# Query, key and value projections as five f32r products of rounded and remaining parts, in place of two f32 products

## The chip, the cores and the metric

One core of one Trainium2 chip runs the whole program. The metric is the device time of one execution in microseconds (us); the lower the better. TensorE (PE in the rows, PEld its weight loads), VectorE (DVE), ScalarE (ACT), GpSimd (POOL) and SyncE (SP, here the queue that issues most DMAs) run side by side and meet at semaphores.

## What is computed

32 images and texts. Each gives 274 tokens of 192 numbers: one class token, 196 patches (an embedding of 768 inputs) and 77 text tokens. Then one attention layer and one mixture of experts, each with a residual:

```
h = concat(patches @ W + b + pos, txt)
n = layernorm(h)
q, k, v = rope(n @ Wq + bq), rope(n @ Wk + bk), n @ Wv + bv        # the change is here
h = h + softmax(causal(q k^T / 4)) v @ Wo + bo                     # 12 heads of 16
n2 = layernorm(h); route each token by softmax(n2 @ Wsc), softmax(n2 @ Wsu)
h = h + common expert (4) + unique expert (4) for the tokens that the common one drops
```

All of it is float32.

## The kernel before

**Two stages.** `attention` (some 50 to 950 us) makes everything up to the routing, and writes the tokens sorted by expert to memory. `experts` (some 960 to 1420 us) runs the experts over tiles of 256 tokens. The change touches `attention` and the constants alone.

**Turns.** The attention stage is a software pipeline of turns t (`for t in map(Turn, range(TURNS))`, lines 612, 749, 870 and 1095, one loop on each engine). In one turn up to six images are at work: `t.new` is embedded, `t.pre` (one older) is projected and rotated, `t.mid` gets the maxima of its scores, `t.at` its softmax weights, `t.fin` its attention output, `t.end` its second norm and routing. 32 images make turns 0 to 36, with some more for the last sorting. An image has two full tiles of 128 tokens; the 18 tokens left over of four images share one further tile, the tail, which goes through once in four turns (`t.tail[k]`).

**Order.** Each engine does its steps in the order in which they are written, so a step that waits holds all behind it. TensorE's order in a turn (lines 612 to 712): M0 (`maxs`, L555), PV1 and PV2 (L594), first half of the embedding E0 (L502), S0 (`scores`, L582), the transposes X of the normed tokens (`turn_tokens`, L511), E1, M1, then V0 and QK0 (`project`, L518 and L519), S1, UT0 and UT1 (L609), QK1, M2, X2, V1, PV0, the tail's transposes XTt, the tail maxima T (`maxs_tail`, L565 and L569), AT, RT, the tail's QKt, the turned heads KQ0 and KQ1 (L544), MT (L701), S2, the tail's Vt, KQ2, WO.

**Banks.** Four PSUM banks serve all small products by turns (`STEADY`, `GEN`), each with a filled and an emptied count. The other four (`R`) hold one round at a time, in the order M0, S0, M1, S1, M2, T, S2 (`ROUNDS`): S1 may start when VectorE has read M1's bank with L976, T when it has read M2's, and M2 when ScalarE's exponentials of S1 (L738) are done (`fill_round`, line 487). T also needs GpSimd's copy of the tail's heads (L902).

**The projections.** The normed tokens `xn` are scaled by VectorE in two pieces of 192 columns (lines 1157 and 1158), turned by TensorE in four transposes of 96 rows (L511) and copied by ScalarE to `xnT` (L729, one copy of 96 x 512). `xnT` and `w_qkv` hold 96 inputs twice, with the bias in a row of ones. `project` then makes two f32 products for a tile, 192 columns for V and 384 for query and key together. VectorE rotates query and key (`rotate`, L1011 and L1012) and GpSimd adds the halves (L861).

**VectorE's order** in a turn (lines 1095 to 1221): WO added to h (L1102), maxima of M0 (L974, L976, L978), statistics, E0 added (L1124), `xn2` scaled (L990, four pieces of 128), E1 added (L1139), statistics, maxima of M1, QK0 rotated, `xn` scaled (L990), the attention output divided (L1017, L1019), QK1 rotated, maxima of M2, maxima of T (L1184), small routing work.

**ScalarE's order**: Usb, exponentials of S0 (L738), copy of X (L729), copy of V0, exponentials of S1, and so on.

**The start.** All constants and the first inputs are DMAs of SyncE's queue (lines 390 to 411). VectorE waits for all of them (line 936) before the turns.

**The experts** already use the form of product that the change brings: weights and tokens each as a rounded part in f32r and the remainder, five products (L1605), with the parts made by ScalarE copies into f32r (L1678, L1685) and VectorE subtractions (L1758, L1760, L1767).

## Time and profile before

| | |
|---|---|
| median of 3 runs | 1409.46 us (1408.58 to 1412.17) |
| profiled execution | 1421.76 us, its span 1420.0 us |
| TensorE busy | 1228.3 us (86%), 12722 matmul instructions |
| VectorE busy | 907.5 us (64%) |
| GpSimd busy | 623.2 us (44%) |
| ScalarE busy | 557.0 us (39%) |
| granted TensorE clock, mean | 0.930 of full speed |

The span runs from the first to the last instruction. A busy share is an average over stages with different limits; what counts for the change is the middle of the attention stage, where turns take 25 to 29 us each, and the start. An f32 product shows as two matmul instructions. The records of neighbouring instructions on an engine overlap by some 0.1 us, so that the distance from start to start is what one costs.

### The profile page before, as it was taken

Reading aid. Unit: us, or ns where it says so; the run is one execution under the profiler, and the core shown is the slowest. Engines: PE = TensorE matmul, PEld = TensorE weight load, DVE = VectorE, ACT = ScalarE, POOL = GpSimd, SP = SyncE. Lnnn points to the kernel's source line nnn. Section 1 sums busy time; section 2 is a strip of 40 time slices with the busy share of each in tenths; the row PEclk is TensorE's granted clock in tenths of the full one; section 3 lists DMA queues with packets and bytes.
Section 4 is the critical chain, followed back from the end, with each engine's and each line's share of the span. In section 5 each row is a group of like instructions: output and inputs, shape, how many; then the busy total and the mean of one; then the engine's idle time right before and its main releaser. Section 6 shows DMA issues by size and latency. Waiting matters only on the chain.

```text
span 1420.0 us, 33305 instructions
## 1 busy us (share of the span) xinstructions
PE 1228.3 (86%) x12722; PEld 1047.9 (74%) x12722; DVE 907.5 (64%) x2064; ACT 557.0 (39%) x959; POOL 623.2 (44%) x996
## 2 busy tenths in 40 slices
PE   1488999999999999999999999746998999996774
PEld 1366777777777777777777777645998999996774
DVE  2366677678778778678678677556987555543331
ACT  0113444443434433443443444413544455553330
POOL 3113333333453453453453453532632777644563
PEclk7689999999999999999999999856999999998887
DMA  3200211211332322331232231347875788885440
GB/s 115 85 20 20 61 55 39 68 54 58 101 112 58 110 100 62 100 111 61 94 115 63 89 100 44 121 152 294 283 262 172 239 281 263 269 267 196 160 131 19
DMA packets 84230, 177.73 MB, mean 125 GB/s; under 512 B 16370, under 2 KB 57594, under 8 KB 84070
## 3 DMA queue, kind: packets, MB, share of 16 engines
q1 hardware_dynamic: 70406, 146.73, 32.1%
q0 software_dynamic: 13664, 28.84, 5.7%
q8 instruction: 104, 1.70, 0.5%
q14 instruction: 56, 0.46, 0.1%
HBM read 128.96 MB, written 50.38 MB: 126 GB/s over the span
## 4 chain that ended last, share of the span: by engine, by line
PE 37%; DVE 22%; issue 12%; POOL 11%; ACT 5%; DMA 4%; SPq 1%; POOLq 0%; DVEq 0%; ACTq 0%
PE y_ps L1616 10%; PE h_ps L1605 7%; DVE capped L974 4%; ACT PT L738 3%; POOL sorted_d L226 3%; PE round_banks L582 3%; DVE xn L990 3%; POOL PT L852 3%; PE gen L502 2%; DVE nm L978 2%; PE round_banks L555 2%; PE gen L544 2%; PE gen L511 2%; DVE nm L976 2%; DMA X<-rows_d,gid 2%
## 5 line engine op out<-in xcount | busy, mean ns | idle before, releaser
L738 ACT ACTIVATE PT<-round_banks 128x1752 f32<-128x1752 f32 x96 | 156.6, 1631 | 176.5 <-PE round_banks L582 176.5
L852 POOL TENSOR_SCALAR_AFFINE_SELECT PT<-PT 128x512 f32<-128x512 f32 x192 | 117.7, 637 | 209.9 <-ACT PT L738 209.4
L1616 PE MATMUL y_ps<-W,Gl 128*128 128x192 f32 x1056 | 192.8, 339 | 6.1 <-issue 6.1
L1616 PEld LDWEIGHTS y_ps<-W,Gl 128*128 128x128 f32 x1056 | 183.2, 200 | 6.4 <-issue 6.4
L1698 ACT ACTIVATE Gl<-h_ps,W 128x256 f32<-128x256 f32 x264 | 116.2, 474 | 178.2 <-PE h_ps L1605 170.1
L1605 PE MATMUL h_ps<-XH,Wh 128*128 128x256 f32 x528 | 151.0, 303 | 4.6 <-DVE Wl L1767 2.9
L502 PE MATMUL gen<-w_emb,xT 128*128 128x192 f32 (+1 forms) x768 | 144.1, 340 | 7.7 <-DMA ident<-in_ident_dram 7.7
L1605 PE MATMUL h_ps<-XH,Wl 128*128 128x256 f32 x528 | 143.2, 291 | 0.0
L974 DVE TENSOR_TENSOR capped<-round_banks,masks_f 128x1024 f32<-128x1024 f32 x96 | 116.3, 1212 | 34.6 <-PE round_banks L555 34.2
L1521 POOL DMA_INDIRECT out_dram<-Y,sid x88 | 91.7, 1042 | 100.7 <-DVE Y L1787 76.7
L502 PEld LDWEIGHTS gen<-w_emb,xT 128*128 128x128 f32 (+1 forms) x768 | 120.6, 173 | 16.0 <-DMA ident<-in_ident_dram 7.7
L582 PEld LDWEIGHTS round_banks<-QKT 32*128 32x128 f32 x2304 | 94.8, 187 | 46.1 <-DVE nm L976 26.2
L582 PE MATMUL round_banks<-QKT 32*128 32x146 f32 (+2 forms) x2304 | 109.4, 317 | 11.1 <-DVE nm L976 9.3
L1767 DVE TENSOR_TENSOR Wl<-W,Wh 128x768 fp32r<-128x768 f32 x88 | 84.2, 958 | 52.7 <-ACT Wh L1678 49.8
L978 DVE TENSOR_REDUCE nm<-capped 128x8 f32<-128x1024 f32 x96 | 116.1, 1209 | 0.0
L555 PEld LDWEIGHTS round_banks<-QKT 32*128 32x128 f32 x1536 | 72.8, 189 | 56.5 <-issue 31.7
L555 PE MATMUL round_banks<-QKT 32*128 32x256 f32 (+1 forms) x1536 | 92.4, 355 | 22.9 <-ACT QKT L746 19.4
L1605 PEld LDWEIGHTS h_ps<-XH,Wh 128*128 128x128 f32 x528 | 106.2, 201 | 5.2 <-DVE Wl L1767 3.2
L1605 PEld LDWEIGHTS h_ps<-XH,Wl 128*128 128x128 f32 x528 | 106.2, 201 | 0.0
L861 POOL TENSOR_TENSOR rr<-ropeA,ropeB 128x384 f32<-128x384 f32 x64 | 66.1, 1033 | 88.0 <-DVE ropeB L1012 88.0
L990 DVE TENSOR_SCALAR xn<-h,mv,rstd 128x128 f32<-128x128 f32 (+1 forms) x192 | 84.0, 494 | 31.7 <-POOL rstd L845 23.5
L226 POOL DMA_INDIRECT sorted_d<-stage,pos x72 | 75.5, 1049 | 45.0 <-DMA stage<-rows_d 30.5
(268 smaller groups left out, 2460.7 us busy)
## 6 DMA issues: line engine op xcount, KB each, us to landing
W<-in_experts_dram SPq DMA_DIRECT2D x44, 771.0 KB, 5.2
W<-in_experts_dram SPq DMA_DIRECT2D x44, 672.0 KB
xT<-in_xT_dram SPq DMA_DIRECT2D x32, 591.0 KB, 4.3
X<-sorted_d SPq DMA_DIRECT2D x38, 450.0 KB, 5.8
stage<-rows_d SPq DMA_DIRECT2D x64, 224.0 KB
rows_d<-xn SPq DMA_DIRECT2D x32, 256.0 KB, 3.1
rows_d<-h SPq DMA_DIRECT2D x32, 192.0 KB, 2.6
out_dram<-h SPq DMA_DIRECT2D x32, 192.0 KB, 3.7
```

What stands on the lines that cost most here:

```text
L226: pool.indirect_dma_start(sorted_d[:, :], bass.IndirectOffsetOnAxis(K.pos[:, 0, c:c + 1], 0), row, None, bounds_check=NX * RN - 1, oob_is_ ...
L502: mm = pe.matmul(g[0:m, 0:D], xT[b % 2][:, c, cols], w_emb[:, c, :], start=(c == 0), stop=(c == EC - 1))
L555: mm = pe.matmul(R[:, i, at:at + (k + 1) * P], q[rows, j, tok(k)], q[rows, JG + j, 0:(k + 1) * P], start=True, stop=True, skip_group_check ...
L582: mm = pe.matmul(R[:, i, at:at + n], q[rows, JG + j, klo:klo + P], q[rows, j, qlo:qlo + n], start=True, stop=True, skip_group_check=True)
L738: act.activation(PT[(JG * b + j) % 2][:], R[:, :, 0:438], ACT.Exp, scale=SCALE).then_inc(exps, 1)
L852: pool.affine_select(x[:, :, at:at + P], x[:, :, at:at + P], [[0, GH], [1, P]], ALU.is_ge, 0.0, base=0, channel_multiplier=-1)
L974: dve.tensor_tensor(capped[:], blocks[:, :, 0:3:2, :], masks[:].rearrange("p (a b k) -> p a b k", a=1, b=1).broadcast_to([P, GH, 2, P]), A ...
L978: dve.tensor_reduce(x[:, :, 0:3:2], capped[:], AX.X, ALU.max, negate=True).then_inc(capped_read, 1)
L990: return dve.tensor_scalar(dst, src, mv[:, which, k, 0:1], rstd[:, which, k:k + 1], ALU.subtract, ALU.mult)
L1605: mm = pe.matmul(h_ps[f % 3][:, 0:ROWS], w[t.par][:, cols], x, start=(k == 0), stop=(k == len(products) - 1))
L1616: mm = pe.matmul(y_ps[t.par][:, k * D:(k + 1) * D], Gl[t.par][:, f, k * P:(k + 1) * P], W[t.i][:, W2O + f * D:W2O + (f + 1) * D], start=(f ...
L1698: act.activation(Gl[t.par][:, f, :], h_ps[f % 3][:, 0:ROWS], ACT.Gelu, bias=W[t.i][:, B1O + f:B1O + f + 1]).then_inc(g_ready, 1)
```

## The change

Tokens and weights are each split into a rounded f32r part and the remainder. The 192 inputs are laid out as 128 and 64: `xn` is scaled in the form of 256 columns (columns 128 to 191 twice), turned in four transposes of 128 rows; `xn_high` holds the rounded parts, with the upper 64 rows of its second half overwritten by the remainder; `xn_low` is the remainder of the first 128; `xn_rest` the rounded last 64 with two rows of ones for the bias. The weights have parts to match (`wq_high`, `wq_low`, `wq_pair`, `wq_rest`), made at the start from three loads in place of one, with ScalarE copies and VectorE subtractions in the PT buffers. `project_in` makes five f32r products in place of two f32 ones. ScalarE copies X in two instructions (`copy_high`), and VectorE makes the two remainders (`lower`), for X between scaling `xn2` and taking E1, for the tail after the maxima of M2.

```diff
+REST = D - P + 2
-        w_qkv = sb("w_qkv", [KC + 1, 2, 3 * D])
+        wq_high = sb("wq_high", [P, 3 * D], F32R)
+        wq_low = sb("wq_low", [P, 3 * D], F32R)
+        wq_pair = sb("wq_pair", [P, 3 * D], F32R)
+        wq_rest = sb("wq_rest", [REST, 3 * D], F32R)
...
-        xn = sb("xn", [P, 2, D])
-        xnT = sb("xnT", [KC + 1, 2, 2 * P])
+        xn = sb("xn", [P, 2, DX])
+        xn_high = sb("xn_high", [P, 2, 2 * P], F32R)
+        xn_low = sb("xn_low", [P, 2 * P], F32R)
+        xn_rest = sb("xn_rest", [REST, 2 * P], F32R)
...
+                    sp.dma_start(wq[0][:, 0:3 * D], A["wq_a"]).then_inc(wq_in, 16)
+                    sp.dma_start(wq[0][:, 3 * D:6 * D], A["wq_b"]).then_inc(wq_in, 16)
+                    sp.dma_start(wq[0][0:REST, 6 * D:9 * D], A["wq_e"]).then_inc(wq_in, 16)
...
+            def turn_pairs(use, i, src, tiles):
+
+                g = fill(use, i)
+                for c in range(2):
+                    for k in range(tiles):
+                        x = src[:, k, c * P:(c + 1) * P] if tiles > 1 else src[:, c * P:(c + 1) * P]
+                        mm = pe.transpose(g[:, (c * tiles + k) * P:(c * tiles + k + 1) * P], x, ident[:])
+                filled(use, i, mm)
+
+            def project_in(use, i, high, low, rest, k, cols):
+
+                g = fill(use, i)
+                o = g[:, 0:cols.stop - cols.start]
+                pe.matmul(o, high[:, 0, tok(k)], wq_high[:, cols], start=True, stop=False)
+                pe.matmul(o, low[:, tok(k)], wq_high[:, cols], start=False, stop=False)
+                pe.matmul(o, high[:, 0, tok(k)], wq_low[:, cols], start=False, stop=False)
+                pe.matmul(o, high[:, 1, tok(k)], wq_pair[:, cols], start=False, stop=False)
+                filled(use, i, pe.matmul(o, rest[:, tok(k)], wq_rest[:, cols], start=False, stop=True))
...
-                    project("V0", t.pre, xnT, w_qkv, 0, slice(2 * D, 3 * D))
-                    project("QK0", t.pre, xnT, w_qkv, 0, slice(0, 2 * D))
+                    project_in("V0", t.pre, xn_high, xn_low, xn_rest, 0, slice(2 * D, 3 * D))
+                    project_in("QK0", t.pre, xn_high, xn_low, xn_rest, 0, slice(0, 2 * D))
...
+            for x in (xn_rest[D - P:REST, 0:P], xn_rest[D - P:REST, P:2 * P], xnt_rest[D - P:REST, :]):
+                act.activation(x, K.ones[D - P:REST, :], ACT.Copy)
+            act.wait_ge(wq_in, 48)
+            act.activation(wq_high[:], wq[0][:, 0:3 * D], ACT.Copy)
+            act.activation(wq_pair[:], wq[0][:, 3 * D:6 * D], ACT.Copy).then_inc(wq_ready, 1)
+            act.activation(wq[1].bitcast(F32R)[0:REST, 0:3 * D], wq[0][0:REST, 6 * D:9 * D], ACT.Copy).then_inc(wq_rounded, 1)
+            act.wait_ge(wq_ready, 2)
+            act.activation(wq_rest[D - P:D - P + 1, :], wq[1][D - P:D - P + 1, 0:3 * D], ACT.Copy).then_inc(wq_ready, 1)
...
+            def copy_high(use, i, high, rest, tiles, done):
+
+                g = take(use, i)
+                act.activation(high[:], g[:, 0:2 * tiles * P].rearrange("p (c t) -> p c t", c=2), ACT.Copy)
+                act.activation(rest[0:D - P, :], g[0:D - P, tiles * P:2 * tiles * P], ACT.Copy).then_inc(done, 1)
...
-                    copy_tokens("X", t.pre, xnT, 2)
+                    copy_high("X", t.pre, xn_high, xn_rest, 2, xh_ready)
...
+            dve.wait_ge(wq_rounded, 1)
+            dve.tensor_tensor(wq_low[:], wq[0][:, 0:3 * D], wq_high[:], ALU.subtract)
+            dve.tensor_tensor(wq_rest[:], wq[0][0:REST, 6 * D:9 * D], wq[1][0:REST, 0:3 * D], ALU.subtract).then_inc(wq_ready, 1)
...
-                scale(LN1T, 0, xnt[:], ht[g % 4][:]).then_inc(xnt_ready, 1)
+                scale_twice(LN1T, 0, xnt[:], ht[g % 4][:]).then_inc(xnt_ready, 1)
+
+            def lower(use, i, high, low, tiles, ready):
+
+                dve.wait_ge(ready, i + 1)
+                g, n, half = G[bank(use, i)], tiles * P, slice(D - P, P)
+                dve.tensor_tensor(low[:], g[:, 0:n], high[:, 0, :], ALU.subtract)
+                emptied(use, i, dve.tensor_tensor(high[half, 1, :], g[half, n:2 * n], high[half, 1, :], ALU.subtract))
...
                     scale_twice(LN2, 1, xn2[b % 2][:, 1, :], h[b % 8][:, 1, :]).then_inc(xn2_ready, 1)
+                if t.pre is not None:
+                    lower("X", t.pre, xn_high, xn_low, 2, xh_ready)
                 if t.new is not None:
...
-                    scale(LN1, 0, xn[:, 0, :], h[b % 8][:, 0, :])
-                    scale(LN1, 1, xn[:, 1, :], h[b % 8][:, 1, :]).then_inc(xn_ready, 1)
+                    scale_twice(LN1, 0, xn[:, 0, :], h[b % 8][:, 0, :])
+                    scale_twice(LN1, 1, xn[:, 1, :], h[b % 8][:, 1, :]).then_inc(xn_ready, 1)
...
                     reduce_max(t.mid, 2)
+                if t.tail[0] is not None:
+                    lower("XTt", t.tail[0], xnt_high, xnt_low, 1, xht_ready)
```

QK1, V1, QKt and Vt change as V0 and QK0 do, and the tail's buffers (`xnt_...`) as the others.

## Rows read from the trace of the kernel before

**Rows 1.** The page: busy time, share of the span, instructions of each engine.
```profile
PE 1228.3 (86%) x12722; PEld 1047.9 (74%) x12722; DVE 907.5 (64%) x2064; ACT 557.0 (39%) x959; POOL 623.2 (44%) x996
```
**Rows 2.** Waits of TensorE, 100 to 880 us: total us, times, longest.
```profile
PE round_banks L582 <- DVE nm L976: 6.7, 10, 0.9
PE round_banks L565 <- DVE nm L976: 5.7, 12, 0.9
PE round_banks L565 <- POOL QKT L902: 4.1, 10, 0.4
```
**Rows 3.** Waits of VectorE, 100 to 880 us.
```profile
DVE h L1102 <- PE gen L527: 76.3, 22, 4.9
DVE h L1139 <- PE gen L502: 32.4, 23, 3.2
```
**Rows 4.** Timeline of TensorE: start, us, work [idle before, what ended it].
```profile
497.72 0.94 PE L555 MATMUL round_banks<-QKT 32*128 32x256 f32 x16
...
499.99 0.81 PE L519 MATMUL gen<-w_qkv,xnT 96*128 96x384 f32 x2
500.75 1.12 PE L582 MATMUL round_banks<-QKT 32*128 32x274 f32 x24
...
503.90 0.94 PE L555 MATMUL round_banks<-QKT 32*128 32x256 f32 x16
...
507.88 0.32 PE L565 MATMUL round_banks<-tmask,identb 128*96 128x18 bf16 x4 [0.38 <-POOL QKT L902]
```
**Rows 5.** Timeline of VectorE, the same turn.
```profile
495.46 1.17 DVE L990 TENSOR_SCALAR xn<-h,mv,rstd 128x128 f32<-128x128 f32 x4 [0.78 <-POOL rstd L845]
497.83 0.35 DVE L1139 TENSOR_TENSOR h<-gen,base 69x192 f32<-69x192 f32 x1 [1.20 <-PE gen L502]
...
500.01 0.68 DVE L976 TENSOR_REDUCE nm<-round_banks 128x4 f32<-128x512 f32 x1
...
502.67 1.34 DVE L990 TENSOR_SCALAR xn<-h,mv,rstd 128x192 f32<-128x192 f32 x2
...
507.05 0.68 DVE L976 TENSOR_REDUCE nm<-round_banks 128x4 f32<-128x512 f32 x1
```
**Rows 6.** Timeline of ScalarE, the same turn.
```profile
496.86 0.58 ACT L729 ACTIVATE xnT<-gen 96x512 f32<-96x512 f32 x1
...
501.94 1.63 ACT L738 ACTIVATE PT<-round_banks 128x1752 f32<-128x1752 f32 x1 [2.07 <-PE round_banks L582]
```
**Rows 7.** Timeline of GpSimd, the same turn.
```profile
502.83 1.06 POOL L861 TENSOR_TENSOR rr<-ropeA,ropeB 128x384 f32<-128x384 f32 x1 [2.11 <-DVE ropeB L1012]
...
507.51 0.27 POOL L902 COPY QKT<-QKTt 128x108 f32<-128x108 f32 x1
```
**Rows 8.** Timeline of VectorE in a turn with a tail.
```profile
442.01 1.90 DVE L990 TENSOR_SCALAR xn<-h,mv,rstd 128x128 f32<-128x128 f32 x4 [1.01 <-POOL rstd L845]
```
**Rows 9.** Chain that ended last, expert stage: start, us, what.
```profile
1159.66 3.92 PE y_ps L1616 x24
1163.58 3.60 PE h_ps L1605 x30
```
**Rows 10.** Instructions on tile XH, expert stage: duration ns min/median/max.
```profile
L1758 DVE TENSOR_TENSOR XL<-xt_ps,XH x44: 414/424/426, 970.9 to 1381.7; 128x256 fp32r<-128x256 f32 x44
L1760 DVE TENSOR_TENSOR XH<-xt_ps,XH x44: 427/428/428, 971.3 to 1382.1; 64x256 fp32r<-64x256 f32 x44
```
**Rows 11.** Instructions on tile Wh, expert stage.
```profile
L1767 DVE TENSOR_TENSOR Wl<-W,Wh x88: 948/958/1035, 967.5 to 1382.6; 128x768 fp32r<-128x768 f32 x88
```
**Rows 12.** Windows: stretch and length, engines' busy us, clock, DMA share, GB/s.
```profile
12.00:20.00 8.00, 1.97 (x12) 1.41 (x10) 0.00 (x0) 0.00 (x0) 0.91 (x7) 0.92 0.70 230
20.00:31.00 11.00, 0.00 (x0) 0.00 (x0) 0.00 (x0) 0.00 (x0) 0.00 (x0) 0.50 0.06 26
```
**Rows 13.** DMA issues: size of one.
```profile
w_qkv<-in_w_qkv_dram SPq DMA_DIRECT2D x1, 436.5 KB
```
**Rows 14.** Timeline of VectorE at the start.
```profile
45.52 0.18 DVE L937 CAST tmask<-tmask_f 128x18 bf16<-128x18 f32 x1 [33.52 <-DMA before<-in_before_dram]
```

More of the change, by code:

```diff
@@ L399, in _ @@
                     load_txt(2)
-                    for dst, src in loads[3:]:
+                    for dst, src in loads[2:]:
                         sp.dma_start(dst[:], A[src]).then_inc(consts_in, 16)
@@ L642, in _ @@
                 if t.pre is not None:
-                    project("QK1", t.pre, xnT, w_qkv, 1, slice(0, 2 * D))
+                    project_in("QK1", t.pre, xn_high, xn_low, xn_rest, 1, slice(0, 2 * D))
                 if t.tail[1] is not None:
@@ L689, in _ @@
                     have("XTt", t.tail[0])
-                    project("QKt", t.tail[0], xntT, w_qkv, 0, slice(0, 2 * D))
+                    project_in("QKt", t.tail[0], xnt_high, xnt_low, xnt_rest, 0, slice(0, 2 * D))
                 if t.tail[9] is not None:
@@ L704, in _ @@
                 if t.tail[0] is not None:
-                    project("Vt", t.tail[0], xntT, w_qkv, 0, slice(2 * D, 3 * D))
+                    project_in("Vt", t.tail[0], xnt_high, xnt_low, xnt_rest, 0, slice(2 * D, 3 * D))
                 if t.pre is not None:
@@ L1920, in build @@
     return nc
-IN_NAMES = ["xT", "txt", "ident", "masks", "tmask", "cosw", "sinw", "base", "biasb", "w_emb", "w_qkv", "w_o", "w_r", "rconsts", "before", "experts"]
+IN_NAMES = ["xT", "txt", "ident", "masks", "tmask", "cosw", "sinw", "base", "biasb", "w_emb", "wq_a", "wq_b", "wq_e", "w_o", "w_r", "rconsts", "before", "experts"]
 def layout(I):
```

30 lines of the change are left out of this document (19 added, 11 removed).

## The prediction, as put on record before the changed kernel was run

> **What bounds the kernel now.** I read the page first, then who waits for whom in the attention stage, then one turn engine by engine, then the start. The page has TensorE busy for 1228.3 us of 1420.0 and VectorE for 907.5 [rows 1]: that speaks for TensorE as the bound, and for a change that shortens its work. The waits say more. Between 100 and 880 us, some 30 turns, TensorE stood before its second scores round (L582) for VectorE's maximum ten times, before the tail maxima (L565) for VectorE twelve times and for GpSimd's copy ten times, 16.5 us in all [rows 2]. So in 22 of 30 turns the tail maxima start when VectorE or GpSimd says so, by a small margin. VectorE has its own idle time in two places: before WO is added to h (76.3 us in 22 waits) and before the second embed half is taken (32.4 us in 23) [rows 3].
>
> One turn shows how these fit. TensorE's 16 matmuls M1 start at 497.72; V0 and QK0 follow; QK0's last product starts at 499.99 and takes 0.65, so TensorE is ready at 500.64. S1 starts at 500.75 [rows 4]. It needs M1's bank read by VectorE: from 497.83 (E1 taken) VectorE works without an idle mark up to that step, which starts at 500.01 and takes 0.68. The same step in M2 starts at 507.05 and gives the bank back at 507.7 [rows 5]. The tail maxima then start at 507.88, after 0.38 us of idle, which GpSimd's copy of 507.51 ended; VectorE's release at 507.7 would have held them nearly as long [rows 4, 5, 7]. In the middle of a turn, from E1 to M2, TensorE and VectorE are level: neither has 0.4 us to spare. VectorE's idle time lies outside that stretch.
>
> **The change part by part.** *TensorE.* An f32 product of 192 columns costs two instructions, and 24 of them take 3.92 us: 0.163 each, 0.327 per product. An f32r product of 256 columns, weights included, is one, and 30 take 3.60: 0.120 [rows 9]. QK now: two products of 384 columns, 2 x 0.653 = 1.31 (QK0's last, from 499.99, leaves 0.11 before S1 at 500.75 [rows 4]). After: five. With 1.5 times the columns each costs 0.180 at most, less if part of the 0.120 is fixed; I take 0.173: 0.87, so 0.44 less, twice a turn. V now: 2 x 0.327 = 0.65. After, 192 columns in f32r, which no row shows: 0.09 (0.75 of 0.120) to 0.327 (the f32 price of the same width) per product, thus 0.45 to 1.63. I take 0.60, the 256-column price unreduced, since the weight load of 128 columns stays the same and that row has both its type and its stationary shape. TensorE's own work so falls by 2 x 0.44 + 2 x 0.05 = 0.98 a turn; at the high end of V it grows by 1.1. The transposes keep their number (four), with 128 rows out in place of 96.
>
> *ScalarE.* The X copy keeps its 512 columns (0.58 at 496.86 [rows 6]) and gets a second one of 64 x 256. Between that row and the 1.63 of 1752 columns lies a slope of 0.85 ns a column, so 256 take some 0.36. It stands behind the exponentials of S0, so X is read no earlier than 496.86.
>
> *VectorE, first addition.* Before it takes E1, it now waits for both X copies and makes two subtractions. The same pair exists in the expert stage: 0.424 and 0.428 by their medians [rows 10], start to start about 0.43, 0.80 for both until the next can begin. High copy starts 496.86, the rest copy lands 0.50 + 0.36 later at 497.72, the subtractions end at about 498.6. E1 began at 497.83 and now begins at 498.56: +0.73. Its idle time before E1 hides the wait for ScalarE, but not the subtractions. TensorE needs them too before V0; M1 ends at about 498.58, so V0 stands 0.1 at most.
>
> From E1 to M1's release VectorE has no gap [rows 5], so S1 starts 0.73 later. TensorE would be ready 0.4 earlier with the cheap V, 0.54 later with the dear one: both are inside 0.73, so V0 and QK0 are hidden either way. QK1's 0.44 runs into the next gate: M2 needs the exponentials of S1, which started at 501.94 and took 1.63 [rows 6], so free at 503.6, against 503.90 [rows 4]. Of the 0.44 only 0.3 counts.
>
> *VectorE, second addition.* xn is scaled in four pieces of 128 columns instead of two of 192. Two took 1.34 at 502.67 with GpSimd adding the rotated halves beside it from 502.83 [rows 5, 7]; four took 1.17 without company [rows 5] and 1.90 with it [rows 8]. So 0 to +0.56; company is the rule at this place, and I take +0.5. It comes before QK1 is rotated, before M2 and before GpSimd's second addition.
>
> *Where these meet.* VectorE reaches M2's release 0.73 + 0.5 = 1.23 late: 508.9. GpSimd's chain follows QK1 and is inside that. TensorE, ready at 507.5 before, is ready at 507.5 + 0.73 - 0.3 - 0.05 = 507.9, or at 508.9 with the dear V. The tail maxima start at about 508.95 to 509.0 instead of 507.88: **+1.1 a turn, and the same for both prices of V.** Behind them TensorE's own work runs to the end of the turn, so nothing is won back. VectorE's free time before WO moves along with it.
>
> *Turns with a tail* (one in four). VectorE is already late there (four pieces without a wait for E1 [rows 8]), so it pays the subtractions alone, 0.80, plus 0.5, plus 0.3 for the tail's scale in halves: 1.6 at the tail maxima. The tail's own subtractions (half as many columns, about 0.5) lie beside TensorE's AT and RT transposes and products. QKt then gives 0.44 back: +1.15. Vt's price lies beside ScalarE's exponentials and four small copies, up to +0.3.
>
> Sum: 28 turns (4 to 31) have all parts: 28 x 1.1 = 30.8. Turns 1 to 3 and 32 have fewer: 4 x 0.9 = 3.6. Together +34.4.
>
> *The start.* The first 50 us wait for constants. From 20 to 31 us the DMA moves 26 GB/s at a share of 0.06, one sixteenth, against 230 GB/s from 12 to 20 [rows 12]: one of the 16 engines works. The one large tensor with an odd count of partitions, 97, is w_qkv, 436.5 KB [rows 13], and at 26 GB/s it takes 17.2 us. It is replaced by two of 128 partitions (2 x 288 KB, 2.6 us at 230 GB/s) and one of 66 partitions, 148.5 KB: 5.8 us if it goes by one engine as 97 do, 0.6 if it spreads as 128 do. The constants, now in at 45.5 [rows 14], come 8.8 to 14.0 earlier; I take 12, since no row tells which of the two 66 is like. Against that stand, behind them, the splits of the weights: ScalarE three copies of 576 columns at 0.64 by the slope above (1.9) and four small ones (0.8), VectorE two subtractions at 0.75 of 0.958 (1.4) [rows 11]; ScalarE's table load happens once in either kernel. With the first tail's extra copy and subtractions (0.9) that is 5.0. Net -7 (-4 to -9).
>
> The Trainium skill, "DMA: Bandwidth & Descriptors", section "Why a DMA increments its semaphore by 16 and not by 1", has the number of engines as the largest up to 16 that divides the outer dimension: 1 for 97, and by it 11 for 66. By that rule the start would be near the -9 end. The trace agrees for 97 (26 GB/s); no row has 66.
>
> 34.4 - 7 = 27.4. The profiled execution took 1421.76 us (span 1420.0), the median of the runs is 1409.46; the steps are waits of the same kind in both, so I add them to the median: **1437 us**.
>
> **The rivals.** (a) *TensorE is the bound and VectorE's additions fall into its 109 us of idle time.* For it: 86% against 64% busy, and the idle time stands right before E1. Then 0.98 a turn and 0.12 for tails come off: -1.1 x 32 = -35, with the start 1367. Against it: 22 of 30 turns gated. Partly so, if the margins in the eight other turns are larger than I think, it ends around 1385 to 1405. Chance 0.11. (b) *VectorE and TensorE share the loss*, ScalarE's copy lands earlier and xn costs nothing more (its low bound): 0.4 a turn, 13 - 9 = +4, 1413. Chance 0.06. (c) *V at 192 columns costs 0.327 a product or more and shows*: then TensorE is level with VectorE at each gate, every jitter counts, and 0.3 to 0.8 a turn more come on: +10 to +26, 1447 to 1463. For it: no row shows f32r narrower than 256. It decides only from about 0.3 a product on, since up to there the 1.1 covers it. Chance 0.17. (d) *f32r brings nothing here*, every product at its f32 price: QK 3.27 and V 1.63, +5.9 a turn, near 1590. The expert rows speak against it; 0.01. (e) The forecast, VectorE paces the middle of the turn: 1428 to 1446, chance 0.65. The spread of the start is inside all of them.
>
> **How the numbers follow.** Forecast (e), 1437. About 0.3%, 4.2 us, is what a measurement of this kernel can tell from no change. Faster holds (a) and a little of (b): 0.12; same is the middle of (b): 0.05; slower the rest: 0.83. The range takes (b), (e), nearly all of (c) and the mild end of (a): 1402 to 1462, which leaves about 0.12 out.
>
> **What would show it.** In the changed profile: E1 taken about 0.7 us later after the X transposes; xn's scaling four pieces of 1.8 to 1.9; the wait of L565 for VectorE grown to some 1 us in nearly every turn if V is cheap, and hardly any wait but the same turn length if it is dear; turns some 1.1 longer; constants in at 31 to 37 us. Start-to-start times of the new products show V's price directly. The forecast is wrong if VectorE's chain between E1 and M2 has slack that I took for work, or if TensorE's waits at L582 and L565 stay where they were.

## The result and the profile after

The change makes the kernel slower: 1467.52 us, median of ten runs (1459.94 to 1471.93), against 1412.69 for ten of the kernel before (1402.33 to 1421.74). The ratio is 1.038, 95% interval 1.035 to 1.042. The profiled execution has a span of 1466.6 us against 1420.0, so the traces differ by 46.6 us; the profiled execution of before was itself 9 us above its median, hence the 54.8 between the medians.

The changed kernel's lines: M `maxs` L588, S `scores` L615, tail maxima T L598 and L602, products L541 to L545, turned heads L577; ScalarE's two X copies L776 and L777; VectorE's subtractions L1063 and L1064, scaling L1041, maxima L1025, L1027 and L1029, divisions L1075 and L1077, E1 L1199, WO added L1160.

The page after, busy times (against [rows 1]):

```profile
PE 1217.1 (83%) x12866; PEld 1068.7 (73%) x12866; DVE 962.5 (66%) x2216; ACT 569.5 (39%) x1006; POOL 623.5 (43%) x996
```

TensorE works 11 us less and VectorE 55 us more. Who waits for whom, TensorE after, 100 to 900 us (total us, times, longest; against [rows 2]):

```profile
PE round_banks L615 <- DVE nm L1027: 33.4, 28, 1.2
PE round_banks L598 <- DVE nm L1027: 23.0, 20, 1.9
...
PE gen L577 <- DVE att L1077: 8.7, 7, 1.7
PE gen L541 <- DVE xn_high L1064: 6.0, 6, 1.0
PE gen L541 <- DVE att L1077: 5.2, 9, 0.6
```

VectorE's maximum held S1 6.7 us in ten turns; it now holds it 33.4 us in 28. The tail maxima's wait for it went from 5.7 to 23.0. GpSimd's copy no longer ends a wait. The largest sum before is not in [rows 2]: M0 stood 17.8 us in 29 waits for ScalarE's copy of the turned heads, and stands 12.7 in 19 now, so it has no part in the loss. VectorE itself still has idle time outside the middle of the turn (against [rows 3]):

```profile
DVE h L1160 <- PE gen L560: 83.8, 21, 6.5
...
DVE xn_low L1063 <- ACT xn_rest L777: 27.3, 22, 3.1
```

The same turn as in [rows 4], now from 518.31 to 544.89. Timeline of TensorE after, from M1:

```profile
527.10 0.94 PE L588 MATMUL round_banks<-QKT 32*128 32x256 f32 x16
528.02 0.36 PE L541 MATMUL gen<-wq_high,xn_high 128*128 128x192 f32 x1
528.22 0.27 PE L542 MATMUL gen<-wq_high,xn_low 128*128 128x192 f32 x1
528.33 0.28 PE L543 MATMUL gen<-wq_low,xn_high 128*128 128x192 f32 x1
...
528.66 0.36 PE L541 MATMUL gen<-wq_high,xn_high 128*128 128x384 f32 x1
528.87 0.34 PE L542 MATMUL gen<-wq_high,xn_low 128*128 128x384 f32 x1
529.04 0.34 PE L543 MATMUL gen<-wq_low,xn_high 128*128 128x384 f32 x1
...
530.93 1.12 PE L615 MATMUL round_banks<-QKT 32*128 32x274 f32 x24 [1.20 <-DVE nm L1027]
...
538.52 0.32 PE L598 MATMUL round_banks<-tmask,identb 128*96 128x18 bf16 x4 [1.04 <-DVE nm L1027]
```

From M1's start to S1 it was 3.03 us and is 3.83; to the tail maxima 10.16 and now 11.42. The five products of V take 0.64 (528.02 to 528.66), the first 0.20 and the others 0.11 each; those of QK take 0.21 for the first and some 0.175 for each other, 0.91 together. Timeline of VectorE after, same turn (against [rows 5]):

```profile
527.10 0.42 DVE L1063 TENSOR_TENSOR xn_low<-gen,xn_high 128x256 fp32r<-128x256 f32 x1 [1.11 <-ACT xn_rest L777]
527.54 0.43 DVE L1064 TENSOR_TENSOR xn_high<-gen,xn_high 64x256 fp32r<-64x256 f32 x1
528.00 0.35 DVE L1199 TENSOR_TENSOR h<-gen,base 69x192 f32<-69x192 f32 x1
...
530.19 0.68 DVE L1027 TENSOR_REDUCE nm<-round_banks 128x4 f32<-128x512 f32 x1
...
532.84 1.80 DVE L1041 TENSOR_SCALAR xn<-h,mv,rstd 128x128 f32<-128x128 f32 x4
...
537.69 0.68 DVE L1027 TENSOR_REDUCE nm<-round_banks 128x4 f32<-128x512 f32 x1
```

It has no idle mark between the subtractions and M2's maximum. ScalarE after (against [rows 6]): from the start of the X copy to E1 it was 0.97 and is 1.78.

```profile
526.22 0.59 ACT L776 ACTIVATE xn_high<-gen 128x512 fp32r<-128x512 f32 x1
526.70 0.37 ACT L777 ACTIVATE xn_rest<-gen 64x256 fp32r<-64x256 f32 x1
```

**The length of turns.** I take a turn from one WO addition to the next. Four follow one another: the turn after one with a tail, two more without, and the one with the tail. At full clock they took 26.2, 25.3, 28.3 and 26.2 us; they now take 27.0, 26.6, 29.8 and 28.0, so 106.0 became 111.4. I call these the clean lengths. Not all turns have them. Windows of the profile after, one per turn (stretch, length, busy us of PE, PEld, DVE, ACT, POOL; granted clock, DMA share, GB/s): the turns at 167.75, 404.98 and 518.31 are of the second kind, those at 257.50 and 491.26 of the first:

```profile
167.75:199.37 31.62, 27.68 (x315) 22.94 (x315) 20.20 (x41) 10.79 (x17) 9.36 (x19) 0.84 0.15 43
...
257.50:287.20 29.70, 26.11 (x323) 21.49 (x321) 21.41 (x47) 12.50 (x22) 8.99 (x19) 0.94 0.17 52
...
404.98:434.75 29.77, 26.95 (x319) 22.73 (x320) 20.05 (x44) 10.79 (x17) 12.99 (x24) 0.89 0.29 92
...
491.26:518.31 27.05, 24.62 (x323) 20.44 (x321) 20.63 (x46) 11.90 (x20) 12.03 (x23) 1.00 0.33 108
518.31:544.89 26.58, 23.72 (x315) 19.71 (x315) 20.01 (x44) 10.43 (x17) 12.10 (x23) 1.00 0.31 102
```

The second kind takes 26.6 us at a mean clock of 1.00, 29.8 at 0.89 and 31.6 at 0.84. In the first 26 turns after the fifth WO addition, 11 have a clock under 1.00; in the kernel before, 2. The first of these turns in finer windows:

```profile
178.00:183.00 5.00, 3.80 (x43) 3.24 (x41) 4.97 (x11) 1.78 (x2) 1.49 (x3) 1.00 0.00 0
183.00:188.00 5.00, 3.37 (x50) 2.41 (x49) 4.93 (x11) 1.50 (x4) 3.06 (x6) 1.00 0.00 0
188.00:193.00 5.00, 4.39 (x42) 3.50 (x43) 3.13 (x5) 0.59 (x1) 0.03 (x1) 0.50 0.02 3
193.00:197.00 4.00, 4.00 (x35) 3.42 (x34) 0.00 (x0) 1.61 (x4) 0.00 (x0) 0.50 0.00 1
```

From 178 to 188 us TensorE is busy 7.2 of 10 us, since it waits for VectorE three times:

```profile
180.36 1.12 PE L615 MATMUL round_banks<-QKT 32*128 32x274 f32 x24 [1.20 <-DVE nm L1027]
...
185.32 0.36 PE L541 MATMUL gen<-wq_high,xn_high 128*128 128x192 f32 x1 [0.58 <-DVE att L1077]
...
188.60 0.46 PE L598 MATMUL round_banks<-tmask,identb 128*96 128x18 bf16 x4 [1.58 <-DVE nm L1027]
```

Then the granted clock is 0.50, which is 1.2 GHz in place of 2.4, for all of the 9 us that follow, in which TensorE is busy nearly all the time. Such waits do not always end so: the turns at 404.98 and 518.31 have the same two waits, 1.20 before S1 and 1.04 before the tail maxima, and the first has a clock of 0.89, the second of 1.00.

**The start.** DMA from 8 to 48 us, in slices of one us: the busy share of 16 engines in tenths, then GB/s. The kernel before:

```profile
DMA  0000589789410000000000002100000000896559
GB/s 23 25 28 28 101 313 272 272 343 288 184 70 23 28 23 28 28 23 28 28 28 23 28 28 80 31 21 21 21 25 26 25 25 25 141 400 175 161 168 374
```

The kernel after:

```profile
DMA  9999950021000000018955590000000478300000
GB/s 295 295 378 397 442 226 28 25 84 29 21 22 22 25 25 25 26 52 200 389 153 172 196 351 0 0 0 0 0 0 0 38 203 344 93 25 11 0 0 0
```

The stretch at some 25 GB/s lasts 22 us before and 11 after. VectorE has the constants at 29.35 in place of 45.52 [rows 14], 16.2 earlier:

```profile
29.35 0.18 DVE L985 CAST tmask<-tmask_f 128x18 bf16<-128x18 f32 x1 [16.94 <-DMA before<-in_before_dram]
```

**The account of the 46.6 us**, from starts of the same instructions in both traces: the first tail is scaled at 38.02 in place of 50.19 (-12.2); the WO addition of the fifth turn at 138.25 in place of 144.98 (so +5.4 up to there); from it to the last one 847.86 in place of 789.04 (+58.8); from there to the end of the span -5.4, nearly all of it in the experts, which the change does not touch. It is no chance of one trace: from the first copy of `Wh` to the end of the span the six traces with f32 projections take 453.8 to 457.9 us, and the nine with the full f32r computation 444.5 to 453.3. No run here shows why. Of the 58.8, the 26 turns in front make +34.5 by their clean lengths and +21.9 by what they are above these (25.2 us after, 3.4 before); the last five add 2.4.

### The profile page after: what moved, and what is told of

Same layout as the page of the kernel before. It is cut to its first block, busy times and chain, and to the rows that moved or that the text cites. A ratio compares the mean times of both kernels' runs of the same rounds, so it can differ in the third digit from the quotient of the medians.

```text
span 1466.6 us, 33793 instructions
## 1 busy us (share of the span) xinstructions
PE 1217.1 (83%) x12866; PEld 1068.7 (73%) x12866; DVE 962.5 (66%) x2216; ACT 569.5 (39%) x1006; POOL 623.5 (43%) x996
## 3 DMA queue, kind: packets, MB, share of 16 engines
q8 instruction: 105, 1.72, 0.5%
## 4 chain that ended last, share of the span: by engine, by line
PE 39%; DVE 29%; issue 9%; ACT 6%; DMA 6%; POOL 5%; SPq 4%; DVEq 0%; POOLq 0%; ACTq 0%
PE y_ps L1678 9%; PE h_ps L1667 6%; DVE xn L1041 5%; DVE capped L1025 5%; ACT PT L786 4%; PE round_banks L615 4%; DVE nm L1029 3%; PE gen L516 3%; PE gen L577 3%; PE gen L627 3%; PE round_banks L588 2%; DVE ropeA L1069 2%; DMA X<-rows_d,gid 2%; DVE nm L1027 1%; DMA stage<-rows_d 1%
## 5 line engine op out<-in xcount | busy, mean ns | idle before, releaser
L900 POOL TENSOR_SCALAR_AFFINE_SELECT PT<-PT 128x512 f32<-128x512 f32 x192 | 117.4, 635 | 231.9 <-ACT PT L786 231.4
L615 PEld LDWEIGHTS round_banks<-QKT 32*128 32x128 f32 x2304 | 101.3, 200 | 70.4 <-DVE nm L1027 46.3
L1667 PE MATMUL h_ps<-XH,Wh 128*128 128x256 f32 x528 | 148.0, 298 | 4.5 <-DVE Wl L1829 2.9
L615 PE MATMUL round_banks<-QKT 32*128 32x146 f32 (+2 forms) x2304 | 117.5, 334 | 40.3 <-DVE nm L1027 37.5
L1025 DVE TENSOR_TENSOR capped<-round_banks,masks_f 128x1024 f32<-128x1024 f32 x96 | 116.3, 1211 | 29.8 <-PE round_banks L588 29.8
L1041 DVE TENSOR_SCALAR xn<-h,mv,rstd 128x128 f32<-128x128 f32 x256 | 105.8, 475 | 31.8 <-POOL rstd L893 23.7
L1029 DVE TENSOR_REDUCE nm<-capped 128x8 f32<-128x1024 f32 x96 | 116.1, 1209 | 0.0
L909 POOL TENSOR_TENSOR rr<-ropeA,ropeB 128x384 f32<-128x384 f32 x64 | 65.3, 1020 | 113.9 <-DVE ropeB L1070 111.4
L588 PE MATMUL round_banks<-QKT 32*128 32x256 f32 (+1 forms) x1536 | 93.0, 357 | 20.6 <-ACT QKT L794 14.9
L588 PEld LDWEIGHTS round_banks<-QKT 32*128 32x128 f32 x1536 | 72.9, 189 | 48.7 <-issue 29.5
```

Of the source, the lines that this page charges most:

```text
L588: mm = pe.matmul(R[:, i, at:at + (k + 1) * P], q[rows, j, tok(k)], q[rows, JG + j, 0:(k + 1) * P], start=True, stop=True, skip_group_check ...
L615: mm = pe.matmul(R[:, i, at:at + n], q[rows, JG + j, klo:klo + P], q[rows, j, qlo:qlo + n], start=True, stop=True, skip_group_check=True)
L900: pool.affine_select(x[:, :, at:at + P], x[:, :, at:at + P], [[0, GH], [1, P]], ALU.is_ge, 0.0, base=0, channel_multiplier=-1)
L1025: dve.tensor_tensor(capped[:], blocks[:, :, 0:3:2, :], masks[:].rearrange("p (a b k) -> p a b k", a=1, b=1).broadcast_to([P, GH, 2, P]), A ...
L1029: dve.tensor_reduce(x[:, :, 0:3:2], capped[:], AX.X, ALU.max, negate=True).then_inc(capped_read, 1)
L1041: return dve.tensor_scalar(dst, src, mv[:, which, k, 0:1], rstd[:, which, k:k + 1], ALU.subtract, ALU.mult)
```

## The experiments

Theory A: VectorE's unbroken stretch from E1 to M2's maximum paces the turn, and TensorE's cheaper products bring nothing; A also says, from run 1 on, that the rest of the loss is TensorE at half clock behind longer waits, which run 7 tests. Theory B: the loss comes from TensorE, its ten narrow products or its transposes of 128 rows.

**1. VectorE's additions on the kernel before.** The f32 products stay; ScalarE's second copy, the two subtractions (into buffers that nobody reads) and the scaling in four pieces come on.

```diff
+                    copy_both("X", t.pre, xnT, 2, xh_ready)
...
+                    lower("X", t.pre, xnT, 2, xh_ready)
...
-                    scale(LN1, 0, xn[:, 0, :], h[b % 8][:, 0, :])
+                    scale_twice(LN1, 0, xn[:, 0, :], h[b % 8][:, 0, :])
```

> The kernel before with its f32 products, to which only VectorE's and ScalarE's additions of the change are put: xn scaled in four pieces, the second copy, and the two subtractions (into spare buffers that nobody reads), for X and for the tail. Theory A (VectorE sets the pace between E1 and the tail maxima, and TensorE's longer waits there let its granted clock fall): 31 turns x 1.3 = +40 from the pace; TensorE has 0.98 us a turn more to do than in the changed kernel, so it waits less and part of the 20 us or so of clock loss stays away: 1450 to 1475. Theory B (the f32r products are what costs, by their rate or by what they do to the clock; VectorE's additions fall into idle time): 1410 to 1420.

Measured: 1471.8 us, ratio 1.042 (1.037 to 1.047); the clean turns sum to 111.7 us in fours (27.3, 26.5, 29.8, 28.1). The loss is there without a single f32r product in the projections. TensorE's waits in it, 100 to 900 us:

```profile
PE round_banks L569 <- DVE nm L985: 20.8, 21, 1.9
PE round_banks L586 <- DVE nm L985: 20.0, 29, 0.7
```

S1 waits in 29 turns, up to 0.7 each and not 1.2, since the f32 products fill part of the time. The clock of its 31 turns is 0.98, not 0.95, and they take 837.7 us in place of 847.9: the dearer products lose nothing per turn (111.7 against 111.4 in fours), and the clock is higher. The whole kernel is no faster for it, since it keeps the late constants of the kernel before.

**2. The products alone.** From the changed kernel, the subtractions are taken out and `xn` is scaled in two pieces, ScalarE repeating columns 128 to 191. It leaves out the remainders of the tokens (ones stand in their place), which changes the routing too: the experts run over 48 tiles in place of 44.

```diff
-                    lower("X", t.pre, xn_high, xn_low, 2, xh_ready)
...
-                    scale_twice(LN1, 0, xn[:, 0, :], h[b % 8][:, 0, :])
+                    scale(LN1, 0, xn[:, 0, 0:D], h[b % 8][:, 0, :])
...
+                    act.activation(xn[:, :, D:DX], xn[:, :, P:D], ACT.Copy).then_inc(xn_twice, 1)
```

> The changed kernel without the two subtractions (the low parts of the tokens are constant ones, so that remainders of the tokens are left out of the result), and with xn scaled by VectorE in two pieces of 192, ScalarE doubling the last 64 columns. The five f32r products stay. Theory A: VectorE's time between E1 and M2 is what it was before, so the turns are as long as before; TensorE's saved 0.98 us turns into waits; the start gives -10: 1395 to 1408, more if those waits lower the clock. Theory B: 1445 to 1470, as the changed kernel. If TensorE were the bound (a third view), its 0.98 would come off each turn: near 1365.

Measured: 1451.96, ratio 1.029 (1.023 to 1.034), which misses the expectation, because its experts take 501.4 us of the span against 456.6 before (from the first copy of Wh, 947.3 and 963.4, to the end). The attention stage can be compared: 785.3 us for the 31 turns (789.0 before), clean turns 105.6 in fours (106.0). All the f32r products, the transposes of 128 rows and ScalarE's second copy cost the turn nothing and bring 0.4 us in four turns. B falls.

**3. Only the subtractions out** (same omission, again 48 tiles), and **4. only the two pieces** (all of the computation stays).

> The changed kernel without the two subtractions alone (the low parts of the tokens are constant ones, so that remainders of the tokens are left out of the result). Theory A: 31 x 0.8 = 25 off for the pace and some 5 to 15 for the clock: 1427 to 1440. Theory B: within 5 of 1467.

> The changed kernel with VectorE scaling xn in two pieces of 192 as before, and ScalarE writing the second copy of the last 64 columns in one instruction. Theory A: 31 x 0.46 = 14 off and some clock: 1440 to 1453. Theory B: within 5 of 1467.

Measured: 1483.8 (1.053, 1.048 to 1.059) and 1433.0 (1.016, 1.011 to 1.020). Both lie outside the ranges that I gave, 44 us above and 7 under. In the first the experts take 494.5 us, so again the attention stage counts. The 31 turns: 847.9 with both additions, 820.9 without the subtractions, 817.0 without the four pieces, 785.3 without either. Clean fours: 111.4, 108.7, 109.0, 105.6 (in the 108.7 the third kind is taken from the two turns at full clock, 29.7; four later ones took 30.2 to 30.3 at 0.94). So the additions take 27 to 36 us each, depending on whether the other is there, and they are about equal, where I had the subtractions at 0.73 and the pieces at 0.5. In clean fours taking out the one gives back 2.7 and the other 2.4, both together 5.8.

**5. X transposed and copied before S0 and its exponentials**, so that the subtractions fall into VectorE's idle time before E1, and **6. the same with two pieces.** The full computation in both.

```diff
-                if t.at is not None:
-                    scores(t.at, 0)
                 if t.pre is not None:
                     pe.wait_ge(xn_ready, t.pre + 1)
                     turn_pairs("X", t.pre, xn, 2)
+                if t.at is not None:
+                    scores(t.at, 0)
```

> The changed kernel with two steps exchanged: TensorE turns X before S0 instead of after, and ScalarE copies X before the exponentials of S0. The copies are then done some 1.1 us earlier than now, while VectorE still scales xn2, and its two subtractions fall into its idle time before E1. Theory A: the 0.8 us a turn is hidden, 25 off and some clock: 1427 to 1442. If not the place of the subtractions but their number is what costs: within 5 of 1467. Against it, the exponentials of S0 come 0.5 later, which GpSimd's masks may feel.

> The exchange of x_first and the two pieces of two_pieces together; the whole result is computed. Theory A: VectorE's stretch between E1 and M2 is as long as before the change, the start gives -10, QKt 0.44 in one turn of four: 1392 to 1408, faster than either kernel. If TensorE's waits lower its clock by themselves even then: up to 1420.

Measured: 1442.8 (1.023, 1.018 to 1.028) and 1413.6 (1.001, 0.998 to 1.004). Both lie above what I expected from theory A, by 1 and 6 us; for the second I had written up to 1420 in case the waits lower the clock even then. The clean fours are 109.1 and some 107, the 31 turns 828.1 and 802.9, against 106.0 and 789.0 in the kernel before: with the subtractions in idle time and the pieces undone the f32r products are still no faster than the f32 ones. Of the 13.9 us that the 31 turns of the second take over those of before, 5.6 are longer clean turns, 3.5 stand above the clean lengths (7 of the 26 turns in front are under a clock of 1.00, 2 before), and 4.8 are in the last five.

**7. Products made twice.** The changed kernel with QK0's and V1's five products made a second time in the same bank: more TensorE work at the places where it waits for VectorE.

```diff
+                for last in range(2 if use in ("QK0", "V1") else 1)[::-1]:
+                    pe.matmul(o, high[:, 0, tok(k)], wq_high[:, cols], start=True, stop=False)
...
+                    mm = pe.matmul(o, rest[:, tok(k)], wq_rest[:, cols], start=False, stop=True)
```

> The changed kernel with QK0's and V1's five products made twice, the second time over the first (start clears the bank): 0.87 and 0.56 us a turn more for TensorE, just before its two waits of about 1.2 and 1.0 us. Theory A with the clock: the work fills the waits, the turn is no longer, and the granted clock stays at full speed in nearly all turns: 1444 to 1456 although TensorE does more. If the lower clock has another cause than the waits: 1467 to 1475. If TensorE is the bound: 1467 + 33 x 1.43 = 1514.

Measured: 1454.2 (1.029, 1.025 to 1.034): with 1.4 us more of products in a turn the kernel is 13 us **faster** than the changed one. TensorE's waits in it, 100 to 880 us:

```profile
PE round_banks L600 <- DVE nm L1029: 12.8, 21, 1.9
...
PE round_banks L617 <- DVE nm L1029: 8.3, 27, 0.3
```

S1 waits 0.3 in place of 1.2. Windows per turn, the first two of the second kind, the last of the first:

```profile
165.93:193.13 27.20, 24.67 (x321) 20.64 (x321) 20.11 (x41) 10.42 (x17) 8.62 (x18) 1.00 0.17 50
...
394.16:420.73 26.57, 25.17 (x325) 21.16 (x325) 20.00 (x44) 10.43 (x17) 12.09 (x23) 1.00 0.32 102
...
478.51:506.00 27.49, 26.02 (x333) 21.87 (x331) 20.71 (x46) 11.96 (x20) 11.98 (x23) 1.00 0.33 106
```

The clean turn of the second kind is as long as before the doubling, 26.57 and 26.58, with TensorE busy 25.2 and not 23.7 us: TensorE is not the bound there. The third and fourth kinds stay as they were too; the first, the last line above, grows from 27.0 to 27.5. The turn at 166 us takes 27.2 in place of 31.6, at a clock of 1.00. Of the first 26 turns 2 are under 1.00 in place of 11, and what they take above their clean lengths falls from 25.2 to 6.8 us. I take this as the clock's share of the loss, some 18 of the 58.8. The 31 turns as a whole are 11.8 us shorter (836.1), since their clean lengths and the last five take some 3 more each. What one trace shows of the clock holds in all runs: its mean over the whole program is 0.916 to 0.926 in each run of the changed kernel and 0.938 to 0.942 in each of this one.

**8. QK0 twice, V1 three times**, in the same way.

```diff
+                for again in range({"QK0": 2, "V1": 3}.get(use, 1)):
```

> The changed kernel with QK0's products made twice and V1's three times: 0.87 and 1.1 us a turn more for TensorE, as much as its waits before S1 and before the tail maxima. If the lower clock follows from those waits: the stretches at half clock become fewer still than with products_twice, and the time stays at 1448 to 1456 although TensorE has 2.0 us a turn more than in the changed kernel. If products_twice gained by something else than the clock: 1460 to 1475.

Measured: 1459.1 (1.033, 1.030 to 1.036), above the range I gave for the clock. The 31 turns take 842.0, at 0.98, in clean fours of 112.4; one turn alone took 35.5 us in place of 28.0. In it TensorE waits 1.72 us for VectorE's division (L1079) before the turned heads at 267.44, and then runs at half clock for some 10 us, which the same wait in the turn at 135.42 did not bring:

```profile
269.00:274.00 5.00, 5.00 (x31) 4.28 (x34) 3.35 (x5) 0.92 (x2) 1.15 (x2) 0.50 0.00 0
274.00:279.00 5.00, 5.00 (x62) 3.92 (x55) 1.55 (x3) 0.99 (x2) 0.00 (x0) 0.50 0.01 3
```

The waits that the added products fill have shrunk, S1's from 33.4 us to 8.4 and the tail maxima's from 23.0 to 2.4; the one before the turned heads has not (8.7 in both). So nothing more is won over run 7: one turn's half clock costs 7.5 us, and the added work begins to cost, 0.6 in four clean turns.

**9. The scaling moved to the end of the turn.** The changed kernel with `xn` scaled after VectorE's small routing work, where it waits for WO anyway.

```diff
-                    dve.wait_ge(rstd_ready[LN1], b + 1)
-                    scale_twice(LN1, 0, xn[:, 0, :], h[b % 8][:, 0, :])
-                    scale_twice(LN1, 1, xn[:, 1, :], h[b % 8][:, 1, :]).then_inc(xn_ready, 1)
...
+                    dve.wait_ge(rstd_ready[LN1], b + 1)
+                    scale_twice(LN1, 0, xn[:, 0, :], h[b % 8][:, 0, :])
+                    scale_twice(LN1, 1, xn[:, 1, :], h[b % 8][:, 1, :]).then_inc(xn_ready, 1)
```

> The changed kernel with VectorE's scaling of xn (four pieces) moved from the middle of the turn to its end, into VectorE's 3 to 4 us of idle time before WO. It stood ahead of both divisions, of QK1's rotation and of M2; the subtractions stay. Theory A (all that VectorE does between E1 and M2 sets the pace): the whole piece, 1.8 us, leaves the stretch; TensorE's wait before the tail maxima (1.04) and before the bank that the divisions free (1.05, 0.58) go, S1's 1.2 stays: some 1.1 a turn, 34 off, and clock: 1420 to 1433. If only the 0.46 by which the four pieces exceed the two count: 1445 to 1453.

Measured: 1394.8 (0.986, 0.981 to 0.991), 25 us under what I expected. The 31 turns take 787.1, clock 0.98, clean fours 105.2. The whole 1.80 leaves the stretch, not just the 0.46 that the change had added, and some 1.5 us a turn of it come through (111.4 to 105.2 in four). At its new place the scaling takes 1.11 in the plain turns, where GpSimd adds nothing at its side. TensorE's wait before the tail maxima is gone. Before S1 it still waits, 36.1 us in 31 waits, yet only one of the 26 turns in front is under a clock of 1.00: waits of 1.2 us at this one place, once a turn, did not bring the loss of clock that the changed kernel has with its further waits. The mean clock is 0.98 again.

**10. Both moves on the changed kernel** (the diffs of runs 5 and 9 together) and **11. the scaling moved on the kernel before**, where it has two pieces (the diff of run 9 with `scale`).

> The changed kernel with X turned and copied before S0, and xn scaled at the end of the turn; the whole result is computed. Theory A: nothing of the additions is left between E1 and M2, so TensorE's own shorter work comes through after S1: tail maxima ready 0.3 to 0.7 earlier than before the change. 31 x 0.5 = 15 and the start's 12 off the kernel before: 1378 to 1395. If TensorE's waits and clock take it back: 1400 to 1412.

> The kernel before with xn scaled at the end of the turn, nothing else. Its tail maxima waited 0.34 to 0.44 in most turns; those go, and TensorE is the bound behind S1: 25 x 0.35 = 9 off, 1400 to 1408. It tells what the move is worth without the f32r products. If VectorE was not the gate there: 1412.

Measured: 1378.2 (0.976, 0.972 to 0.980) and 1389.8 (0.983, 0.978 to 0.988). The 31 turns: 773.2 and 772.6. Clean fours: 103.0 and 103.9. The move is worth 23 us to the f32 kernel as well, 16 of them in the 31 turns, and I had expected half of that at most. Of the 1.34 us moved out of its stretch 0.5 a turn come through, from 106.0 to 103.9 in four; the rest does not: TensorE no longer waits before the tail maxima, so its own work sets the pace there.

**12. The loads alone.** The kernel before with `w_qkv` loaded as 96 partitions and 1, and **13. with `w_o` and `w_r` so too.**

```diff
+                    sp.dma_start(w_qkv[0:KC], A["w_qkv"][0:KC]).then_inc(consts_in, 16)
+                    sp.dma_start(w_qkv[KC:KC + 1], A["w_qkv"][KC:KC + 1]).then_inc(consts_in, 16)
```

> The kernel before with w_qkv loaded in two DMAs, 96 partitions and the one of the bias, in place of one of 97. If one DMA engine carries the 97 (17 us) and the 96 spread: the constants come 14 to 16 us earlier and the time falls by as much, 1397 to 1400. If the start is hidden: no change.

> The kernel before with w_qkv, w_o and w_r each loaded as 96 partitions and one. split_load took 13 off with w_qkv alone. w_o is 145.5 KB, 5.7 us at 26 GB/s, and w_r's short rows some 2 to 3: if these too are carried by one engine, another 6 to 9 off: 1390 to 1395. If something else ends the start by then: 1400.

Measured: 1399.9 (0.990, 0.984 to 0.996) and 1392.5 (0.988, 0.983 to 0.993). VectorE has the constants at

```profile
28.41 0.18 DVE L939 CAST tmask<-tmask_f 128x18 bf16<-128x18 f32 x1 [15.99 <-DMA before<-in_before_dram]
```

and, with all three split, at

```profile
23.63 0.18 DVE L942 CAST tmask<-tmask_f 128x18 bf16<-128x18 f32 x1 [11.21 <-DMA before<-in_before_dram]
```

17.1 and 21.9 us earlier than in the kernel before. DMA in the same 40 us of run 12, for comparison with the two above:

```profile
DMA  9999800210000000089555900046820000000007
GB/s 305 359 387 384 330 33 28 82 29 22 21 21 25 26 25 25 25 207 369 146 174 185 383 27 0 0 47 236 317 70 23 12 0 0 0 0 0 0 0 113
```

The stretch at 25 GB/s is as long here (12 slices) as in the changed kernel (11), though the changed one also has the load of 66 partitions. So those 148.5 KB did not go by one engine, where they would have taken 5.8 us more.

**14. and 15. The best of both forms:** both moves and the split `w_o` and `w_r` on the changed kernel; the late scaling and all split loads on the f32 kernel.

```diff
+                    for dst, src in ((w_o, "w_o"), (w_r, "w_r")):
+                        sp.dma_start(dst[0:KC], A[src][0:KC]).then_inc(consts_in, 16)
+                        sp.dma_start(dst[KC:KC + 1], A[src][KC:KC + 1]).then_inc(consts_in, 16)
```

> x_first_late_scale with w_o and w_r loaded as 96 partitions and one. all_loads_split had 5 to 10 off from these: 1368 to 1374.

> The kernel before with its f32 products, xn scaled at the end of the turn and the three loads split: what the f32r products are worth beside the best of the rest. 21 off before_late_scale for the start: 1367 to 1374. Against x_first_late_split it has longer turns (103.9 against 103.0 us in four) and no splitting of weights at the start (4): the two should end within 6 of each other, the f32r one 3 to 6 ahead by the turns and 4 behind by the start.

Measured: 1368.5 (0.968, 0.965 to 0.971) and 1373.8 (0.972, 0.969 to 0.976). The first computes everything and beats both kernels: 3.2% under before, 6.7% under the changed one. Waits of VectorE in it, 100 to 850 us, where 83.8 had been in the changed kernel up to 900:

```profile
DVE h L1163 <- PE gen L563: 45.2, 23, 2.8
```

The idle time before WO is now in use. Their 31 turns take 773.4 and 773.0 us. Behind these equal sums stand two differences: the clean fours of the f32r form are shorter (103.0 and 103.9, some 6 us in 26 turns), and it loses as much again, since 3 of its 26 turns in front are under a clock of 1.00 and none of the other's. In the profiled executions what the f32r form is ahead does not come from the attention stage: it ends its last WO addition 3.1 us later than the other (891.4 and 888.4) and its span 6.4 earlier. The medians differ by 5.3 us. The runs spread over 1361 to 1371 and 1364 to 1380, and the two intervals overlap.

## Why the prediction was wrong

The direction held, and so did the part of the mechanism that the sum has: slower, by VectorE's additions between E1 and M2, with TensorE's savings hidden. The part that it leaves out, TensorE's clock, made the time wrong. 1467.5 us lies above the range's end of 1462, and the added time is 54.8 where I had 27.4. By its steps:

**TensorE's products: right.** V 0.64 (taken 0.60), QK 0.91 (taken 0.87). The f32 pair of V0 that they replace had taken 0.76 (498.58 to 499.34 in the trace of before), not 0.65. f32r at 192 columns costs 0.11 a product, near the low bound of 0.09. The premise of rival (c) was false, although its band of 1447 to 1463 lay nearest to the result: that would have been luck. Run 2 shows the products harmless, run 7 that QK0's and V1's even doubled lengthen only one kind of turn in four, by 0.5.

**E1 0.73 later: 0.81.** A little short. S1 came 0.80 later, as the step says, and the waits behave as I wrote for a cheap V: present in nearly every turn, 1.2 and 1.04.

**Scaling +0.5, the same in each turn: right in three kinds and wrong in the fourth.** The plain turn has 1.80 for 1.34, +0.46. In the turn with the tail the trace has

```profile
700.44 2.46 DVE L1041 TENSOR_SCALAR xn<-h,mv,rstd 128x128 f32<-128x128 f32 x4
```

where the kernel before had 1.34 as well: +1.12. GpSimd adds and then masks beside it (L909, L900) for the whole of the piece; in the plain turn it adds for 1.04 of the 1.80. The row that I took for the scaling without company, 1.17, did have GpSimd at work beside it, but on a DMA issue (495.52, 1.09 us), and [rows 8] has the masks (442.11, 1.22 us). From M1 to the tail maxima that turn is 1.99 longer (11.09 to 13.08), not 1.6.

**"The tail maxima start 1.1 later": 1.26 in plain turns, 1.99 in tail turns.** The 0.16 is E1's 0.08 and the rest of what I cut off at the gate (GpSimd's copy had stood 0.1 to 0.2 behind VectorE and stands there no more).

**"Behind them TensorE's own work runs to the end, so nothing is won back": right in plain turns** (1.26 to the tail maxima, 1.28 in the turn). The turn after a tail got 0.8 for its 1.23. The tail turn, for which I wrote QKt's 0.44 off, gave back 0.17: Vt's products then wait half a microsecond for the tail's rotation (L1070), a gate that I had covered with a range only.

Together four clean turns cost 5.4 us where the steps make 3 x 1.1 + 1.15 = 4.45. Over 36 turns this is some 8 us of the miss.

**The term that is not in the sum, and the step that failed: the clock.** I costed each turn at full clock, as the kernel before shows it [rows 2 to 7], and wrote of waits growing to about 1 us only as a sign to look for, not as a cause. Behind several such waits TensorE's granted clock was 0.50, in the turn at 167.75 for some 10 us (2 x 0.16 x 31.6). The 26 turns in front took 22 us more above their clean lengths than those of before, and run 7 took 18 of them back by nothing but more work in the waits. By what rule the clock falls stays open: the same waits came with 1.00 in one turn and 0.89 in another. With the 8 us above, that makes the turns' 64.2 us (5.4 + 58.8) out of 34.4. The sign could be had from the trace of before, windows of two turns of the second kind:

```profile
488.95:515.85 26.90, 25.98 (x311) 20.79 (x311) 18.69 (x41) 10.26 (x16) 12.10 (x23) 0.94 0.31 101
...
596.86:622.16 25.30, 24.38 (x311) 19.47 (x311) 18.69 (x40) 10.16 (x16) 12.10 (x23) 1.00 0.34 108
```

1.6 us for one such turn, which I read as a stray one and left out.

**The start, -7: -12.2.** Constants 16.2 earlier, where I took 12 and gave 14.0 as the end. The 66 partitions did not go by one engine. The Trainium skill, "DMA: Bandwidth & Descriptors", section "Why a DMA increments its semaphore by 16 and not by 1", gives 11 engines for 66 and 1 for 97 (the largest number up to 16 that divides the outer dimension). The runs agree as far as they tell: 97 moves at a sixteenth of the share, 66 and 96 do not. Beside that, the DMA moved up to 442 GB/s in the slices of the 128-partition loads, where I had reckoned with 230. The splits behind the constants and the rest of this stretch cost 4.0 (8.67 from the constants to the first tail in place of 4.67), not 5.0.

**The base.** I added the sum to the median, since the steps are the same in each run. The profiled execution lay 9 us above its median; 46.8 us between the profiled executions is 54.8 between the medians. The miss of 27.4 us in the added time is then the turns' 29.8 (64.2 for 34.4), less 5.2 at the start, less 5.4 behind the turns, where the sum has no term, and these 8.0, which the two traces do not show. The median of before itself rose from 1409.46 to 1412.69 with more runs, 3.2 us more of the distance from 1437.

The rivals: (a), TensorE as the bound, falls with runs 1, 2 and 7. (b) falls, since xn's pieces do cost 0.46 and more. (d) falls by the durations of the products.

## What to carry to other kernels

Before a step of a loop is made cheaper on the engine that is busiest, find the stretch without an idle mark on any engine, here VectorE from E1 to M2's maximum: work put into it costs its full length here, and work moved out of it to where that engine waits (runs 9 and 11) pays until another engine sets the pace: some 1.5 us a turn in the changed kernel, 0.5 in the kernel before, where TensorE was nearly level. Where an edit makes TensorE wait about a microsecond at several places of a turn, price the granted clock too: look up a turn at the lower clock in the trace, and keep one such case in the range. A load that shows as a long stretch at one sixteenth of the DMA's share is worth splitting: 97 partitions as 96 and 1 brought 14 us here.

## What the hardware showed that I had not expected

- More work on TensorE made the kernel faster: 1454.2 against 1467.5 us, with 1.4 us more products per turn, because the granted clock stayed at 1.00 in 24 of 26 turns in place of 15.
- An f32r product behind other work took 0.20 us at 192 columns, those that followed in the same bank 0.11; at 384 columns 0.21 to 0.26 and some 0.175. So five of them cost 0.64 and 0.91, where the f32 pairs of V0 and QK0 had cost 0.76 and 1.31.
- VectorE's scaling of four pieces of 128 columns took 1.11 us where GpSimd stood idle for most of it, 1.17 beside a DMA issue of GpSimd, 1.80 beside GpSimd's addition, and 2.46 beside its addition and masks in the turn with the tail, for the same instructions.
- Splitting one load of 97 partitions in 96 and 1 brought the constants 17 us earlier.
- The experts, whose code is the same in all, took 444.5 to 453.3 us in the nine traces with the full f32r projections and 453.8 to 457.9 in the six with f32 ones; the cause is open.
